# Scan of -log a with exponentials over four feature tiles, and another order of work where attention gives way to the FFN

## The diff under test

Sigmoid r is written as f32 into `ub`; VectorE multiplies it by -8 log a and clips it, so that `r16` holds -log a itself, and scans that with a cap of 80. The exponentials then need no scale by feature and take four feature tiles each. The guard on 1 - a^2 is a floor on -log a (bf16) in place of a minimum on a^2 (f32). Chunk c's square roots move into chunk c on ScalarE, between the evictions of o. At the change of phases the norm of FFN chunk 0 moves from VectorE to ScalarE, its squares and GpSimd's scalars for it into chunk 7, its difference behind the scan; `mul_q(1)` goes ahead of h's last scan, and chunk 1's add, norm, difference and mix stand ahead of the evictions of FFN chunk 0.

```diff
@@ sync_program: transpose_t3
-                    on.wait_ge("n3", SUB * c + s + 1)
                     if c >= 1:
+                        on.wait_ge("n3", SUB * (c - 1) + s + 1)
                         on.wait_ge("fh", c)
                     else:
+                        on.wait_ge("n30", s + 1)
@@ gpsimd_program
                 if c == LAST - 1:
                     q_scale(0)
-                    ln3_rstd(0)
                 if c == LAST:
 ...
                     weight("fk", "w_fk")
-                    weight_fv(fva, 0, "w_fva")
+                    ln3_rstd(0)
                     on.wait_ge("pi", 8 * NCH)
                     weight("fr", "w_fr")
+                    weight_fv(fva, 0, "w_fva")
+                    q_scale(1)
                     on.wait_ge("hs", 8 * NCH)
                     weight_fv(fvb, 4, "w_fvb")
-                    q_scale(1)
@@ scalar_program
 ...
-                a.activation(r16[:, m, :], bank(m), AF.Sigmoid, bias=col(V_WRB, m), scale=1.0
+                    on.wait_ge("sqrt", 2 * c)
+                a.activation(ub[:, m, 1:CH + 1], bank(m), AF.Sigmoid, bias=col(V_WRB, m), scale=1.0
                              ).then_inc(S["sgr"], 1)
 ...
+            def exp_s(c, hf):
+
+                on.wait_ge("uc", 2 * c + hf + 1)
+                on.wait_ge("fl", 2 * c + hf + 1)
+                fs = slice(4 * hf, 4 * hf + 4)
+                a.activation(ub[:, fs, 1:CH + 1], r16[:, fs, :], AF.Exp, bias=0.0, scale=-2.0
+                             ).then_inc(S["es"], 1)
 ...
+                a.activation(gb[:, fs, :], dq[:, fs, :], AF.Exp, bias=0.0, scale=-1.0
+                             ).then_inc(S["eg"], 1)
 ...
-                on.wait_ge("mn", 2 * c + hf + 1)
-                on.wait_ge("eg", 8 * (c + 1))
+                on.wait_ge("es", 2 * c + hf + 1)
+                on.wait_ge("eg", 2 * c + hf + 1)
 ...
+            def norm3_first(s):
+
+                on.wait_ge("rs3", 1)
+                on.wait_ge("tr1%d" % s, 16 * (NCH - 1))
+                a.activation(n3[:, s, :], X[0][:, s, :], AF.Identity, bias=nb3[:, s:s + 1],
+                             scale=rs3[:, s:s + 1]).then_inc(S["n30"], 1)
 ...
             for c in range(NCH):
-                if c >= 1:
-                    for hf in range(2):
-                        sqrt(c - 1, hf)
                 for m in range(KC):
                     sig_r(c, m)
+                if c == LAST:
+                    for s in range(SUB):
+                        square_x2(0, s)
                 for m in range(KC):
                     if m == 4 and c >= 1:
                         for hf in range(2):
                             cast_h(c - 1, hf)
+                        if c == LAST:
+                            for s in range(SUB):
+                                norm3_first(s)
 ...
+                if c < LAST:
+                    for m in range(KC):
+                        evict_xc(c + 1, m)
 ...
                 elif c < LAST:
-                    for m in range(4):
-                        evict_xc(c + 1, m)
-                        exp_s(c, m)
-                    for m in range(4, KC):
-                        evict_xc(c + 1, m)
-                    for m in range(4, KC):
-                        exp_s(c, m)
-                    for s in range(SUB):
-                        if c == LAST - 1:
-                            evict_o(c - 1, s)
-                            square_x2(0, s)
-                        else:
-                            exp_g(c, 2 * s)
-                            exp_g(c, 2 * s + 1)
-                            evict_o(c - 1, s)
-                    if c == LAST - 1:
-                        for m in range(KC):
-                            exp_g(c, m)
+                    exp_s(c, 0)
+                    exp_g(c, 0)
+                    evict_o(c - 1, 0)
+                    exp_s(c, 1)
+                    exp_g(c, 1)
+                    evict_o(c - 1, 1)
+                    sqrt(c, 0)
+                    evict_o(c - 1, 2)
+                    sqrt(c, 1)
+                    evict_o(c - 1, 3)
 ...
                     for h in range(4):
                         relu(0, h)
+                    for s in range(SUB):
+                        square_q(1, s)
                     sig_f(0, 0)
                     cast_h(LAST, 0)
                     sig_f(0, 1)
                     cast_h(LAST, 1)
                     for s in range(SUB):
-                        square_q(1, s)
+                        square_x2(1, s)
                     sig_f(0, 2)
                     sig_f(0, 3)
                     for s in range(SUB):
-                        square_x2(1, s)
+                        square_o(2, s)
                     for s in range(SUB):
                         evict_o(LAST, s)
-                    for s in range(SUB):
-                        square_o(2, s)
@@ vector_program
+            def scan_w(c, m):
 ...
+                v.tensor_scalar(r16[:, m, :], ub[:, m, 1:CH + 1], lcol[:, 0, m:m + 1], -LOG_CLIP,
+                                ALU.mult, ALU.min).then_inc(S["cl"], 1)
 ...
+            def floor_w(c, hf):
+
+                on.wait_ge("us", 8 * c + 4 * hf + 4)
+                v.tensor_single_scalar(r16[:, 4 * hf:4 * hf + 4, :], r16[:, 4 * hf:4 * hf + 4, :], W_MIN, ALU.max
+                                       ).then_inc(S["fl"], 1)
 ...
                 if c >= 1:
-                    if c == LAST:
-                        for s in range(SUB):
-                            norm3(0, s)
                     for hf in range(2):
                         mul_u(c - 1, hf)
                     for m in range(KC):
                         scan_h(c - 1, m)
                     carry_h(c - 1)
-                    if c == LAST:
-                        shift_diff(0)
                 for m in range(KC):
-                    scan_r(c, m)
+                    scan_w(c, m)
                     if m == 3:
                         steps(c, 0)
-                        carry_r(c, 0)
+                        carry_w(c, 0)
+                        floor_w(c, 0)
                         mul_t(c, 0)
                     if m == 6:
                         mul_t(c, 1)
                 if c == LAST:
+                    shift_diff(0)
                     mix_k(0)
                 steps(c, 1)
-                carry_r(c, 1)
+                carry_w(c, 1)
+                floor_w(c, 1)
 ...
-                min_s(c, 0)
 ...
-                min_s(c, 1)
             mix_r(0)
             halo_f(0)
+            for s in range(SUB):
+                mul_q(1, s)
             for hf in range(2):
                 mul_u(LAST, hf)
             for m in range(KC):
                 scan_h(LAST, m)
-            for s in range(SUB):
-                mul_q(1, s)
 
             for c in range(NCH):
                 if c == 0:
+                    for s in range(SUB):
+                        add_x2(1, s)
                     for hf in range(2):
                         square_k(0, hf)
                     for s in range(SUB):
-                        add_x2(1, s)
-                    for s in range(SUB):
                         norm3(1, s)
                     for s in range(SUB):
                         mul_q(2, s)
+                    shift_diff(1)
+                    mix_k(1)
+                    for j in range(8):
+                        evict_v(0, j)
+                    mix_r(1)
+                    halo_f(1)
+                    for s in range(SUB):
+                        add_x2(2, s)
+                    continue
```

More of the change, by code:

```diff
@@ L27 @@
 LOG_CLIP = float(np.log(np.float32(1e-7)))
+W_MIN = float(-0.5 * np.log1p(-1e-6))
 WNAMES = ("wr", "wi", "ow", "fr", "fk", "fv")
@@ L48 @@
     "ev1", "sgr", "sgi", "xc", "es", "eg", "sqrt", "hb", "oe", "sqo", "sqq",
-    "sx", "rl", "sgf", "sv", "n4",
-    "bn", "bna", "ln1", "cl", "us", "dl", "uc", "t", "mn", "u", "hs", "hc", "q",
+    "sx", "rl", "sgf", "sv", "n4", "n30",
+    "bn", "bna", "ln1", "cl", "us", "dl", "uc", "t", "fl", "u", "hs", "hc", "q",
     "x2", "n3", "dd", "xkm", "xk", "xrm", "xr", "fh", "ka", "v", "y",
@@ L83, in build_nc @@
         vecs = sb("vecs_sb", [128, NV], F32)
-        lcol = sb("lcol", [128, 4, KC], F32)
+        lcol = sb("lcol", [128, 3, KC], F32)
+        cap = sb("cap", [128, 1], F32)
         constvals = [LN_EPS, 1.0, 1.0 / D]
@@ L360, in gpsimd_program @@
             g.memset(mhalf[:, :], -0.5)
+            g.memset(cap[:, :], 80.0)
             g.memset(ln1F[:, :, HALO - 3:HALO], 0.0)
@@ L578, in sig_r @@
                 if c >= 1:
-                    on.wait_ge("us", 8 * c)
-                    on.wait_ge("es", 8 * c)
-                a.activation(r16[:, m, :], bank(m), AF.Sigmoid, bias=col(V_WRB, m), scale=1.0
+                    on.wait_ge("sqrt", 2 * c)
+                a.activation(ub[:, m, 1:CH + 1], bank(m), AF.Sigmoid, bias=col(V_WRB, m), scale=1.0
                              ).then_inc(S["sgr"], 1)
@@ L597, in evict_xc, with exp_g @@
```

(78 more changed lines are left out.)

## The computation

```python
def attn(x):                                   # x is already layer-normed
    x_conv = causal_depthwise_conv(x, conv_weight, conv_bias)     # 4 taps
    r_t = sigmoid(x_conv @ Wr_w.T + Wr_b)
    i_t = sigmoid(x_conv @ Wi_w.T + Wi_b)
    a_t = sigmoid(log_a) ** (8.0 * r_t)
    b_t = sqrt(clip(1.0 - a_t * a_t, 1e-06, None)) * (i_t * x_conv)
    log_A = clip(cumsum(log(clip(a_t, 1e-07)), axis=1), -80.0, None)
    h = exp(log_A) * cumsum(b_t * exp(-log_A), axis=1)
    return rmsnorm(h @ out_w.T, norm_w)

def ffn(x):                                    # x is already layer-normed
    xr = mu_r * x + (1.0 - mu_r) * x_prev      # x_prev: one token earlier
    xk = mu_k * x + (1.0 - mu_k) * x_prev
    return sigmoid(xr @ W_r.T) * (square(relu(xk @ W_k.T)) @ W_v.T)

x = x + layernorm(attn(layernorm(x)))
x = x + layernorm(ffn(layernorm(x)))
```

## Baseline

| what | before |
|---|---|
| median of 3 runs | 816.06 us (814.97 to 816.12) |
| the profiled execution's own time; its span on the slowest core | 815.08 us; 813.5 us |
| spans of the eight cores | 805.8 to 813.5 us |
| busy: TensorE, VectorE, ScalarE, GpSimd | 745.3 (92%), 632.5 (78%), 565.7 (70%), 219.5 us (27%) |
| 100 to 350 us: TensorE busy in each 50 us | 46.50, 44.74, 47.38, 45.63, 48.23 us |
| 400 to 440 and 440 to 480 us: TensorE busy in each 40 us | 34.49, 32.54 us |
| 520 to 560 and 560 to 600 us: TensorE busy in each 40 us | 39.73, 39.73 us |
| granted clock, 400 to 440 / 480 to 600 / 660 to 780 us | 0.91 / 0.80 to 0.81 / 1.00 |

### Its profile

How to read it: one execution, slowest core, us unless ns; L and a number is a source line. 1 busy time by engine, 2 the same in 40 slices (tenths; PEclk the granted TensorE clock), 3 DMA queues, 4 the chain that set the end, 5 groups by cost and what they waited for, 6 DMA issues and landing times.

```text
span 813.5 us, 12420 instructions; the slowest of 8 cores (805.8 to 813.5 us)
## 1 busy us (share of the span) xinstructions
PE 745.3 (92%) x3680; PEld 335.9 (41%) x3744; DVE 632.5 (78%) x926; ACT 565.7 (70%) x794; POOL 219.5 (27%) x422
## 2 busy tenths in 40 slices
PE   5797989898999979998979969999999999999994
PEld 4443434343444434443434424344444444444442
DVE  5658997979989997995989596786768778686624
ACT  4568777897978889788868647586763748554434
POOL 3101000010100103001000157374554737543413
PEclk8798999999999989999989988888888899999998
DMA  7998509057170533528965946466382645705112
GB/s 164 201 206 168 117 1 259 1 132 232 26 233 2 170 89 85 175 65 229 158 171 139 289 143 167 143 146 217 104 230 81 141 171 139 224 1 156 53 52 104
DMA packets 94851, 113.58 MB, mean 140 GB/s; under 512 B 65856, under 2 KB 69952, under 8 KB 94784
## 3 DMA queue, kind: packets, MB, share of 16 engines
q1 hardware_dynamic: 86448, 100.20, 42.7%
q0 software_dynamic: 8336, 12.58, 10.4%
HBM read 76.06 MB, written 33.55 MB: 135 GB/s over the span
## 4 chain that ended last, share of the span: by engine, by line
PE 48%; DVE 20%; issue 15%; ACT 9%; DMA 4%; POOL 3%; DVEq 1%; ACTq 0%; POOLq 0%; SPq 0%
PE PS L447 31%; PE PS L533 13%; DVE gb L905 7%; DMA w_a<-wr 3%; PE PS L420 3%; DVE dq L874 3%; ACT gb L609 2%; DVE ub L866 2%; DVE r L860 2%; ACT dq L617 2%; ACT junk L573 2%; DVE bnst L841 1%; ACT tb L588 1%; POOL tmp L283 1%; DMA xin<-x 1%
## 5 line engine op out<-in xcount | busy, mean ns | idle before, releaser
L533 PE MATMUL PS<-xc,w_a 128*128 128x512 bf16 x502 | 124.6, 411 | 13.1 <-DVE ob L997 7.1
L420 PE MATMUL PS<-xc,w_a 128*128 128x512 bf16 x502 | 115.3, 389 | 7.6 <-ACT xc L596 6.6
L447 PE MATMUL PS<-w_c,hb 128*128 128x512 bf16 x497 | 113.1, 385 | 7.8 <-ACT xc L596 6.3
L420 PE MATMUL PS<-xc,w_b 128*128 128x512 bf16 x504 | 113.2, 383 | 4.3 <-ACT r L581 3.8
L866 DVE TENSOR_TENSOR_SCAN ub<-r,ub,lcol 128x512 f32<-128x512 bf16 x64 | 82.2, 1284 | 7.5 <-DVE r L860 1.7
L533 PEld LDWEIGHTS PS<-xc,w_a 128*128 128x128 bf16 x512 | 53.1, 104 | 83.6 <-issue 51.7
L420 PEld LDWEIGHTS PS<-xc,w_a 128*128 128x128 bf16 x512 | 51.0, 100 | 70.7 <-issue 13.5
L573 ACT ACTIVATE junk<-ob 128x1024 bf16<-128x1024 f32 x32 | 33.5, 1047 | 66.3 <-DVE ob L997 66.2
L447 PEld LDWEIGHTS PS<-w_c,hb 128*128 128x128 bf16 x512 | 50.1, 99 | 71.2 <-issue 14.6
L420 PEld LDWEIGHTS PS<-xc,w_b 128*128 128x128 bf16 x512 | 50.1, 99 | 66.5 <-issue 8.3
L294 POOL TENSOR_SCALAR tmp<-mv 128x2 f32<-128x2 f32 x16 | 8.0, 501 | 256.9 <-DVE mv L844 256.7
(11 more groups left out here) (128 smaller groups left out, 1231.6 us busy)
## 6 DMA issues: line engine op xcount, KB each, us to landing
xin<-x SPq DMA_DIRECT2D x44, 512.0 KB, 7.0
qt<-y SPq DMA_DIRECT2D x32, 512.0 KB, 4.5
y<-ob SPq DMA_DIRECT2D x31, 512.0 KB, 4.0
y<-ob SPq DMA_DIRECT2D x7, 2048.0 KB, 11.9
ub<-x SPq DMA_DIRECT2D x12, 512.0 KB, 6.9
gb<-x SPq DMA_DIRECT2D x8, 512.0 KB, 9.3
w_a<-wr POOLq DMA_DIRECT2D x2, 1024.0 KB, 21.2
w_b<-wi POOLq DMA_DIRECT2D x2, 1024.0 KB, 30.2
```

Of the source, the lines that this page charges most:

```text
L420: mm = pe.matmul(bank(m), wsb[name][:, k, m * 128:(m + 1) * 128], xc[:, k, :], start=(k == 0), stop=(k == KC - 1))
L447: mm = pe.matmul(bank(j), act[:, k, s * 128:(s + 1) * 128], rhs(k)[:, half * 512:(half + 1) * 512], start=(k == 0), stop=(k == KC - 1))
L533: mm = pe.matmul(bank(m), wsb["fk"][:, k, m * 128:(m + 1) * 128], xk[:, k, :], start=(k == 0), stop=(k == KC - 1))
```

## On the chip

Change in run time: +2.8%.

| what | before | after |
|---|---|---|
| median | 815.62 us (814.97 to 816.12, 4 runs) | 838.68 us (837.12 to 854.78, 4 runs) |
| ratio after to before | | 1.0277, 95% interval 1.0257 to 1.0297 |
| span of core 5 | 810.9 us | 833.3 us |

The account below looks back on a forecast made before the run. TensorE is busiest (92% of the span), but a loop through ScalarE and VectorE sets its period before the phases change. Gains 3.0 + 0.5 + 7.0 = 10.5 us, less about 2 and up to 1: 816.1 - 8.1 = 808.0 us, range 798 to 817.

Parts of the forecast that it names:

- The loop of attention: Attention before the phases change: scans, product, evictions, exponentials and square root set TensorE's period; called even, 0 to +1 us in all.
- by the rate: VectorE in attention: two floors in bf16, about 0.65 us each by the 0.34 us minimum's rate, replace two minima of 1.22.
- The prediction's way of ending slower: Late evictions of o hold back gates about 2 us in six chunks, ScalarE's squares and norm delay sigmoids: 821 us; slower 0.16.
- Without the squares chunk 6 ends 3 to 4 us earlier: Change of phases: h's scan ends 3 to 4 us earlier and TensorE's 3.04 us wait goes.
- Of the 5.36 us before the first FFN matmuls most stays: TensorE's wait before FFN chunk 0: most stays, as difference and mix follow scan and floor; 0.5 us gained in the sum.
- The 7.05 us should close: TensorE's 7.05 us wait closes as chunk 1's scaling, norm and mix precede evictions of chunk 0's output; 7.0 us gained.
- about 2 us of new waits: Deduction from the gain at the change of phases: new waits on ScalarE's squares, about 2 us.

## Looking back

### Why the prediction was wrong

**The loop of attention is nearly even, as forecast.** In each chunk of attention the scans, the product that frees the convolution's output, evictions, exponentials and square roots form a loop, and the prediction had it unchanged, 0 to +1 us in all. VectorE's copy that ends each scan of h, core 5, chunks 0, 5 and 6, before, then after:

```profile
93.65 0.17 DVE L910 COPY hcar<-gb 128x8 f32<-128x8 f32 x1
...
336.61 0.17 DVE L910 COPY hcar<-gb 128x8 f32<-128x8 f32 x1
388.96 0.17 DVE L910 COPY hcar<-gb 128x8 f32<-128x8 f32 x1
```
```profile
87.89 0.17 DVE L915 COPY hcar<-gb 128x8 f32<-128x8 f32 x1
...
329.10 0.17 DVE L915 COPY hcar<-gb 128x8 f32<-128x8 f32 x1
377.17 0.17 DVE L915 COPY hcar<-gb 128x8 f32<-128x8 f32 x1
```

Five loops took 243.0 us and take 241.2. The exponentials on four tiles take 1.906 us (1.9 forecast), the multiplication and clip of r with its f32 input 0.133 us more than the minimum that stood there (0.1). The floor takes 0.687 us (0.65); the forecast had this "by the rate" of the minimum, but four times 0.34 us is 1.34, so the figure does not follow from the row it named. The prediction's way of ending slower, evictions of o holding back the next chunk's gate by 2 us, is real but small: two waits of 0.90 and 0.52 us in most chunks, inside the loop's slack. Not forecast, and not explained by a run, is that the first chunk's scan ends 5.8 us earlier on core 5. The cores differ here: 91.0 to 96.1 us before (median 92.9), 86.9 to 90.1 after (median 89.2), and 87.5 to 91.4 in the kernel with the scan and exponentials alone, which is the same program up to there. Some 4 us are the change's, the rest of core 5's 5.8 us is scatter.

**Without the squares chunk 6 ends 3 to 4 us earlier: right.** Four squares left ScalarE's order ahead of the square root, and VectorE's stop for GpSimd went. Chunk 6's loop took 52.4 us (388.96 - 336.61) and takes 48.1, and TensorE's wait of 3.3 us on core 5 behind it is gone. With squares and norm put back, the loop took 53.1 us and TensorE waited 3.6.

**"Of the 5.36 us before the first FFN matmuls most stays": this step failed, and it is the main cause.** The wait became 28.7 us on core 5 (4.0 before) and 29.1 on the slowest core. The prediction followed the norm, the difference and the mix of FFN chunk 0 through the orders of ScalarE and VectorE, and put the four DMA transposes between norm and difference at nothing. They were free before because they left just in time: the last was issued 1.1 us ahead of the first FFN weight load. That load goes out when gate r of chunk 7 is done, at 372.2 us in the changed kernel. The change put the squares for the norm behind gate r's last sigmoid on ScalarE (the first began at 373.1 us) and the norm itself behind more of chunk 7's evictions and casts, so the transposes had to come behind the load. They left 12 us behind it, and two more loads were issued within 2.5 us; issue to landing rose from a median of 3.3 to 23.0 us, and VectorE stood still for 23.4 us. Two runs show it from both sides. In the kernel before, one wait that let the same transposes start with the loads took cores 4 to 7 from a median of 811.7 to 837.6 us. In the changed kernel, the loads held back until the transposes had landed took it from 838.7 to 822.6 us, with a landing of 3.5 us, although the loads then came too late. The trace before had a warning: the 28 transposes of attention, with stores and loads about them, took 3.1 to 18.8 us to land on core 5.

By the Trainium skill's page "DMA: Bandwidth & Descriptors", section "Issuing engines are not separate DMA queues", DMAs started by different engines run on the same 16 DMA engines and interleave with each other. The traces agree, and show what a turn costs. In the kernel before with that one wait, from 385 to 411 us, the loads from GpSimd's queue moved 2030 packets (4.09 MB) and the transposes from the sync engine's queue 2030 (0.50 MB). So the transposes, small packets in great number, took a median of 24.9 us in place of 3.3, while the load of `fk` beside them took 18.2 us and 18.3 without them.

**"The 7.05 us should close": right there, and lost beside it.** The prediction moved chunk 1's scaling, norm and mix ahead of the evictions of chunk 0's output, and FFN chunk 1 indeed no longer waited for these. But ScalarE had chunk 2's squares ahead of the evictions of attention's last output, and their input came late from the DMA engines, so TensorE waited 10.2 us on core 5 where 1.3 had stood; "about 2 us of new waits" was mis-sized. With the norm put back this wait was 8.5 us, and with the evictions also ahead of the squares 1.3 again. The residual of chunk 2, put behind mix r, cost 4.1 us more: adding it earlier brought that kernel from 819.1 to 815.0 us.

**The sum.** On core 5 the change gained 6.9 us up to chunk 7's gate, lost 20.2 to the start of FFN chunk 0 and 10.5 to its last product, gained 5.0 from there to chunk 1 and lost 3.6 in the rest: +22.4 us. With the norm of FFN chunk 0 put back, the evictions ahead of chunk 2's squares and chunk 2's residual ahead of mix r, the kernel took 815.0 us, 0.9971 of the time before (0.9936 to 1.0006), so no gain is shown for what is left of the change. Even the scan and the exponentials alone, with the order of before, took 820.3 us: by ending gate r earlier they released the weight load ahead of the last transpose, which then took 19.8 us to land on core 5. Why the 3 us with which the best of these kernels enters FFN chunk 1 shrink to 0.9 at the end of core 5, at the same granted clock of 0.959, was not tried.

### What to carry to other kernels

Put the DMA transfers between two engines' operations into the sum like operations, and price them beside what else will be in flight at their new time; a median time to landing holds only for the traffic that it was measured in. When an engine becomes faster, look for the loads that its end releases: here a gate that ended earlier let a weight load overtake a small transfer on the critical path. On an engine that works in order, an operation that waits for a load does not belong ahead of an eviction on which TensorE waits.

### What the runs showed of the hardware that was not expected

- Four transposes of 128 x 1024 bf16 that land in 3.3 us with no load under way take 23.0 to 24.9 us (medians, core 5) beside weight loads of 1 and 2 MB, about seven times as long.
- The queues take turns by packet, not by bytes: in 26 us 2030 packets of about 2 KB for the loads and 2030 of 256 bytes at most for the transposes. The transposes ran at a ninth of the packet rate that they had without a load; the 2 MB load took 18.2 us against 18.3.
- The issue is held up too: one transpose held the sync engine for up to 19.8 us in the changed kernel and 22.7 in the kernel before with the hold (1.25 to 1.33 us in the kernel before), the changed kernel's four for 31.2 us instead of 5.4, and what stands behind them in that queue waits: a store of 2 MB left at 415.8 us, when the last was through.
- Less than a microsecond of order decides: in the kernel with the scan and exponentials alone, a transpose issued 0.4 us behind the start of a load took 19.8 us on core 5, while its three predecessors took 3.3; on two cores of the same execution, where the load came 0.4 and 0.6 us behind the last transpose, the slowest took 7.1 and 3.4 us.
